# Block-diagonal score matmuls over 128 rows made into pairs over 64 rows

## The chip, the cores and the metric

The kernel runs on 1 core of one Trainium2 chip. The metric is the device time of one execution in microseconds (us); lower is better.

## What is computed

One gated cross-attention layer followed by a gated mixture of experts, for 8 batches of 256 queries and 512 keys, width 128, 16 heads of 8. Cut to what matters:

```python
q = (layernorm(x) @ Wq + bq)            # 8 x 256 x 128, 16 heads of 8
k = (ctx @ Wk + bk)                      # 8 x 512 x 128
v = (ctx @ Wv + bv)
scores = einsum('bhqd,bhkd->bhqk', q, k) / sqrt(8)
scores = where(mask == 0, -inf, scores)
x = x + tanh(g0) * (softmax(scores) @ v @ Wo + bo)
# then: layernorm, top 2 of 8 experts (silu(gate) * up, down), weighted sum, gated add to x
```

The mask drops the first 384 keys of every batch with these inputs, so the kernel takes its short path over the last 128 keys (one key tile, `nt == 1`, `depth == 2`).

## The kernel before

The kernel has a setup (layernorm, transposes, weight loads), the attention with the router (about 40 to 200 us of the profiled execution), a table of expert tiles, the experts (40 tiles of 128 records, about 230 to 323 us) and a last weighted sum. The change touches only the attention.

The attention handles one batch per iteration and is software pipelined by hand: `iteration` in each engine's function lists the steps, each with an offset in batches. Four heads form a group: a batch has four groups `j` of `G` = 4 heads. A head has 32 rows (`GR`): its 8 values three times (a high and a low part of the number, so that fp32r products come out exact enough) and a mask row. A group so fills 128 rows. To get four heads' scores out of one contraction over 128 rows, one operand is block diagonal: `kbd` holds for each head its 32 rows and zeros elsewhere, over 4 x 128 columns; `qbd` the same for the queries, over 4 x 256 columns.

- `by_query(v)` (L887): scores with the queries on the output's partitions, only for the row maxima. Two matmuls, one for each half of the 256 queries; each has 128 rows of `qd` as weights and streams the 512 columns of `kbd`, and each fills one PSUM bank of `s1_ps`. VectorE's `most` (L655) reduces both banks, 128x1024, to 8 maxima in `mraw`. The next `by_query` waits for that (`mx`).
- `turn_most` (L901) transposes the maxima; ScalarE copies them to `mT`.
- `by_key(m)` (L915, L918): scores with the keys on the partitions. For each half `a` of the four heads one matmul of 512 columns (weights `kd`, moving `qbd`) into one bank of `s2_ps`, then two matmuls of 256 columns that add the negated maxima (weights `sel`, moving `mT`). ScalarE's `exps` (L537) makes `pt` of both banks.
- `values(m)` (L934, L936): probabilities times values and denominators. Each instruction fills 32 output partitions (the profile writes 128*32), four of them side by side.

Other steps on TensorE: `q_project` (L852), `k_project` (L864, L865), `v_project` (L874), `project_out` (L943), `turn_rows` (L951), `logits` (L957), `rank` (L969 to L976). Other steps on VectorE: `q_split` (L616), `k_split` (L635), `v_out` (L645), `most_all` (L672 to L678), `divide` (L686, L688), `residual` (L697), `deviations` (L716 to L726, with a power on GpSimd, L470), `records` (L733 to L740), `choices`, `ranks`.

TensorE's order within an iteration (offset in batches in brackets): q_project 0 (2), rank (-2), by_key 0 (0), by_query 0 (1), q_project 1 (2), project_out (-1), by_key 1, values 0, v_project (1), by_query 1, k_project (2), by_key 2, values 1, by_query 2, turn_rows (-1), by_key 3, logits (-1), by_query 3, values 2, values 3, turn_most (1). `values 0` of a batch waits until `residual` has read the same PSUM bank.

Of the kernel before, what the change touches and what calls it, by code (L numbers as in the profile page):

```python
# [26 lines left out]
P = 128  # L27
# [3 lines left out]
G = 4  # L31
BL = H // G
GR = P // G
QT = SQ // P
# [21 lines left out]
def wait(eng, sem, value):  # L56

    if isinstance(value, int) and value <= 0:
        return
    eng.wait_ge(sem, value)  # L60


def build(nc, x, ctxT, mask, wq, bq, wk, bk, wv, bv, wo, bo, g, wr, wgate, wup, wdown, out):
    ctx = ExitStack()
    with ctx:
# [78 lines left out]
        def att(name, shape, dt=F32):  # L144
            return attention_memory.enter_context(nc.sbuf_tensor(name, shape, dt))
# [12 lines left out]
        mraw = att("mraw", [P, KT, QT, H])  # L158
# [35 lines left out]
        s1_ps = s_ps[:, 0:2, :]  # L194
        s2_ps = s_ps[:, 2:4, :].rearrange("p a b -> p (a b)")
# [152 lines left out]
        def attention(nt, depth):  # L348
            def part(tensor, at, shape):
                size = 1  # L350
                for s in shape:
                    size *= s
                v = tensor[:, at[0]:at[0] + size]
                at[0] += size
                letters = "abcde"[:len(shape)]
                if len(shape) > 1:
                    v = v.rearrange(f"p ({' '.join(letters)}) -> p {' '.join(letters)}",
                                    **{k: s for k, s in zip(letters[:-1], shape[:-1])})
                return v

            at = [0]
            qbd = part(arena_r, at, (depth, BL, G, SQ))
            kbd = part(arena_r, at, (2, BL, G, P))
            assert at[0] <= BD
            qd = part(arena_r, at, (depth, BL, SQ))
            kd = part(arena_r, at, (depth, nt, BL, P))
# [37 lines left out]
            def kbuf(u, kt):  # L404
                return u if nt == 1 else kt % 2

            def k_uses(at, kt):

                n, i, u = at
                return i + 1 if nt == 1 else n * (nt // 2) + (kt // 2 + 1)  # L410
# [177 lines left out]
            def vector_(dve):  # L588
# [59 lines left out]
                def most(at, v):  # L648

                    n = at[0]  # L650
                    kt, j = v // BL, v % BL
                    dve.wait_ge(T["s1"], n * U + (v + 1))
                    if v == 0:
                        wait(dve, T["mlo"] if nt == 1 else T["mall"], n)
                    dve.tensor_reduce(mraw[:, kt, :, j * G:(j + 1) * G],  # L655
                                      s1_ps[:, :, :].rearrange("p a (g k) -> p a g k", g=G),
                                      AX.X, ALU.max).then_inc(T["mx"], 1)

                def most_all(at):
# [143 lines left out]
                def general(at):  # L803
                    mask_rows(at)
                    ones_in(at)
                    q_split(at)
                    for kt in range(nt):
                        k_split(at, kt)
                        v_out(at, kt)
                        for j in range(BL):  # L810
                            most(at, kt * BL + j)
                    most_all(at)
                    divide(at)
                    residual(at)
                    sent_before(at)
                    for part_ in (deviations, records, logits_out, choices, ranks):
                        part_(at)

                def iteration(on, first):
                    on(2, mask_rows)  # L820
                    if first:
                        on(2, k_split, 0)
                    on(1, ones_in)
                    on(1, most, 0)
                    on(-1, residual)
                    on(-1, deviations)
                    on(-1, records)
                    on(1, v_out, 0)
                    on(1, most, 1)
                    on(2, q_split)  # L830
                    on(1, most, 2)
                    if not first:
                        on(2, k_split, 0)
                    on(-1, logits_out)
                    on(1, most, 3)
                    on(1, most_all)
                    on(-1, choices)
                    on(0, sent_before)
                    on(0, divide)
                    on(-1, ranks)  # L840
# [4 lines left out]
            def tensor_(pe):  # L845
# [31 lines left out]
                def by_query(at, v):  # L877

                    n, i, u = at
                    kt, j = v // BL, v % BL  # L880
                    if v == 0:
                        pe.wait_ge(T["q_spl"], n + 1)
                    if j == 0:
                        pe.wait_ge(k_bd[kbuf(u, kt)], k_uses(at, kt) * 64)
                    wait(pe, T["mx"], n * U + v)
                    for t in range(QT):
                        mmi = pe.matmul(s1_ps[:, t, :], qd[:, u, j, t * P:(t + 1) * P],  # L887
                                        kbd[:, kbuf(u, kt), j, :, :].rearrange("p g k -> p (g k)"), start=True,
                                        stop=True)
                    mmi.then_inc(T["s1"], 1)  # L890

                def turn_most(at):
# [11 lines left out]
                def by_key(at, m):  # L904

                    n, i, u = at
                    kt, j = m // BL, m % BL
                    if m == 0:
                        pe.wait_ge(q_bd[u], (i + 1) * 64)
                        pe.wait_ge(k_cp[u], (i + 1) * nt * 16)  # L910
                        pe.wait_ge(T["mT"], n + 1)
                    wait(pe, T["ex"], n * U + m)
                    for a in range(2):
                        o = s2_ps[:, a * 512:(a + 1) * 512]
                        pe.matmul(o, kd[:, u, kt, j, :], qbd[:, u, j, 2 * a:2 * a + 2, :].rearrange("p g q -> p (g q)"),  # L915
                                  start=True, stop=False, skip_group_check=True)
                        for gr in (2 * a, 2 * a + 1):
                            mmi = pe.matmul(o[:, (gr % 2) * SQ:(gr % 2 + 1) * SQ], sel[:, j * G + gr, :],  # L918
                                            mT[:, :], start=False, stop=(gr % 2 == 1), skip_group_check=True)
                    mmi.then_inc(T["s2"], 1)  # L920
# [59 lines left out]
                def general(at):  # L980
                    q_project(at, 0)
                    q_project(at, 1)
                    for kt in range(nt):
                        k_project(at, kt)
                        v_project(at, kt)
                        for j in range(BL):
                            by_query(at, kt * BL + j)
                    turn_most(at)
                    for m in range(U):
                        by_key(at, m)  # L990
                        if m:
                            values(at, m - 1)
                    values(at, U - 1)
                    project_out(at)
                    turn_rows(at)
                    logits(at)
                    rank(at)

                def iteration(on, first):
                    if first:  # L1000
                        on(2, k_project, 0)
                    on(2, q_project, 0)
                    on(-2, rank)
                    on(0, by_key, 0)
                    on(1, by_query, 0)
                    on(2, q_project, 1)
                    on(-1, project_out)
                    on(0, by_key, 1)
                    on(0, values, 0)
                    on(1, v_project, 0)  # L1010
                    on(1, by_query, 1)
                    if not first:
                        on(2, k_project, 0)
                    on(0, by_key, 2)
                    on(0, values, 1)
                    on(1, by_query, 2)
                    on(-1, turn_rows)
                    on(0, by_key, 3)
                    on(-1, logits)
                    on(1, by_query, 3)  # L1020
                    on(0, values, 2)
                    on(0, values, 3)
                    on(1, turn_most)
# [379 lines left out]
```

## Time and profile before

| | |
|---|---|
| device time, median of 3 runs | 345.04 us |
| the three runs | 345.63, 341.97, 345.04 us |
| profiled execution, first to last instruction | 342.2 us |
| TensorE busy in it | 237.9 us (70%) |
| VectorE busy | 210.2 us (61%) |
| ScalarE busy | 138.4 us (40%) |
| GpSimd busy | 116.9 us (34%) |

The profile records one execution. Its span, 342.2 us, is the time between its first and last instruction; no separate device time is recorded for that execution, and the span lies within the three timed runs. A matmul's duration includes its way through the array, so the busy time of TensorE overstates how long the array is occupied: what one matmul costs in a stream is read from the distance between starts.

### The profile page before, as it was taken

Reading aid. Unit: us, or ns where it says so; the run is one execution under the profiler, and the core shown is the slowest. Engines: PE = TensorE matmul, PEld = TensorE weight load, DVE = VectorE, ACT = ScalarE, POOL = GpSimd, SP = SyncE. Lnnn points to the kernel's source line nnn. Section 1 sums busy time; section 2 is a strip of 40 time slices with the busy share of each in tenths; the row PEclk is TensorE's granted clock in tenths of the full one; section 3 lists DMA queues with packets and bytes.
Section 4 is the critical chain, followed back from the end, with each engine's and each line's share of the span. In section 5 each row is a group of like instructions: output and inputs, shape, how many; then the busy total and the mean of one; then the engine's idle time right before and its main releaser. Section 6 shows DMA issues by size and latency. Waiting matters only on the chain. (4 is left out here: it accounts for less than half of the span.)

```text
span 342.2 us, 6686 instructions
## 1 busy us (share of the span) xinstructions
PE 237.9 (70%) x1761; PEld 192.1 (56%) x1762; DVE 210.2 (61%) x594; ACT 138.4 (40%) x290; POOL 116.9 (34%) x119
## 2 busy tenths in 40 slices
PE   0043677999998988899687430199898989899200
PEld 0033355777675756566455320099897979898100
DVE  7972254488879797989876747035454545454036
ACT  1020633666654645464434300244453535454034
POOL 9450000002062432516062456454343434344300
PEclk9999986999998999999999855569999999999955
DMA  6790234040504223140400001242121212110067
GB/s 196 219 294 23 61 69 122 10 114 19 126 32 106 50 72 84 39 115 31 123 33 7 26 25 37 49 86 69 48 65 47 62 54 55 54 23 12 11 174 195
DMA packets 33292, 25.97 MB, mean 76 GB/s; under 512 B 4557, under 2 KB 30288, under 8 KB 33264
## 3 DMA queue, kind: packets, MB, share of 16 engines
q1 hardware_dynamic: 30672, 20.83, 24.0%
q0 software_dynamic: 2592, 4.81, 4.4%
q8 instruction: 12, 0.20, 0.2%
q14 instruction: 16, 0.13, 0.2%
HBM read 11.38 MB, written 6.38 MB: 52 GB/s over the span
## 5 line engine op out<-in xcount | busy, mean ns | idle before, releaser
L1178 POOL DMA_INDIRECT places<-yrow,desti x40 | 38.8, 970 | 54.6 <-DVE yrow L1236 51.6
L470 POOL TENSOR_TENSOR rstd<-var,halves 128x2 f32<-128x2 f32 x8 | 5.7, 712 | 127.4 <-DVE var L726 127.4
L655 DVE TENSOR_REDUCE mraw<-s_ps 128x8 f32<-128x1024 f32 x32 | 39.0, 1220 | 15.1 <-PE s_ps L887 14.9
L1229 DVE TENSOR_TENSOR acts<-silu,s_ps 128x352 f32<-128x352 f32 x40 | 20.9, 521 | 37.3 <-ACT silu L1200 37.3
L1287 PE MATMUL k_ps<-wd_sb,actsT 128*128 x240 | 34.6, 280 | 5.7 <-ACT actsT L1206 3.3
L479 POOL DMA_INDIRECT lists<-hrec,rowi x32 | 34.6, 1081 | 11.0 <-issue 8.8
L537 ACT ACTIVATE pt<-s_ps 128x1024 f32<-128x1024 f32 x32 | 32.4, 1013 | 13.3 <-PE s_ps L918 13.3
L1287 PEld LDWEIGHTS k_ps<-wd_sb,actsT 128*128 128x128 f32 x240 | 29.9, 191 | 8.2 <-issue 8.0
L1200 ACT ACTIVATE silu<-s_ps 128x352 f32<-128x352 f32 x40 | 18.5, 463 | 30.9 <-PE s_ps L1263 30.9
L915 PE MATMUL s_ps<-arena_r 128*128 128x512 f32 x64 | 29.3, 458 | 1.5 <-ACT pt L537 1.2
L918 PEld LDWEIGHTS s_ps<-mT,sel 128*128 128x128 f32 x128 | 25.2, 197 | 3.2
L918 PE MATMUL s_ps<-mT,sel 128*128 128x256 f32 x128 | 26.4, 288 | 0.0
L887 PE MATMUL s_ps<-arena_r 128*128 128x512 f32 x64 | 23.7, 453 | 2.9 <-DVE mraw L655 1.7
L1263 PE MATMUL s_ps<-w_hi,x_hi 128*128 x80 | 23.9, 381 | 0.0
L934 PE MATMUL pv_ps<-pt,arena 128*32 128x256 f32 x256 | 21.1, 389 | 2.0 <-DVE xn L697 2.0
L1255 PE MATMUL q_ps<-ident,rec 128*128 128x128 f32 x40 | 11.7, 292 | 14.5 <-DMA rec<-lists 13.8
L852 PE MATMUL q_ps<-xnT,wq_sb 128*128 128x256 f32 (+1 forms) x64 | 19.9, 440 | 2.4 <-ACT q_t L511 2.1
L936 PE MATMUL pv_ps<-pt,arena 128*32 128x256 f32 x256 | 20.5, 379 | 0.0
L522 ACT ACTIVATE k_t<-k_ps,bk_sb 128x128 f32<-128x128 f32 x32 | 9.1, 367 | 27.8 <-PE k_ps L865 27.8
L1263 PE MATMUL s_ps<-w_lo,x_hi 128*128 x80 | 20.4, 337 | 0.0
L1272 PE MATMUL m_ps<-ident,acts 128*128 128x128 f32 x120 | 20.0, 276 | 0.0
L1263 PE MATMUL s_ps<-w_hi,x_lo 128*128 x80 | 19.9, 331 | 0.0
(153 smaller groups left out, 509.9 us busy)
## 6 DMA issues: line engine op xcount, KB each, us to landing
arena_r<-arena_r SPq DMA_DIRECT2D x32, 128.0 KB, 2.4
rec<-lists SPq DMA_DIRECT2D x40, 64.5 KB, 1.9
arena_r<-k_new SPq DMA_DIRECT2D x32, 64.0 KB, 2.0
arena_r<-k_new SPq DMA_DIRECT2D x8, 256.0 KB, 2.4
w_lo<-in_wgate SPq DMA_DIRECT2D x1, 1408.0 KB, 8.7
w_lo<-in_wup SPq DMA_DIRECT2D x1, 1408.0 KB, 12.6
wd_sb<-in_wdown SPq DMA_DIRECT2D x2, 512.0 KB, 12.7
x_sb<-places SPq DMA_DIRECT2D x4, 256.0 KB, 4.5
```

The source lines that it names most:

```text
L479: pool.indirect_dma_start(lists, bass.IndirectOffsetOnAxis(ap=rowi[:, u, t, k:k + 1], axis=0), hrec[:, u, t, k, :], None, bounds_check=BLA ...
L537: act.activation(pt[:, m % 2, :], s2_ps, ACT.Exp, scale=SCALE).then_inc(T["ex"], 1)
L655: dve.tensor_reduce(mraw[:, kt, :, j * G:(j + 1) * G], s1_ps[:, :, :].rearrange("p a (g k) -> p a g k", g=G), AX.X, ALU.max).then_inc(T["m ...
L887: mmi = pe.matmul(s1_ps[:, t, :], qd[:, u, j, t * P:(t + 1) * P], kbd[:, kbuf(u, kt), j, :, :].rearrange("p g k -> p (g k)"), start=True, ...
L915: pe.matmul(o, kd[:, u, kt, j, :], qbd[:, u, j, 2 * a:2 * a + 2, :].rearrange("p g q -> p (g q)"), start=True, stop=False, skip_group_chec ...
L918: mmi = pe.matmul(o[:, (gr % 2) * SQ:(gr % 2 + 1) * SQ], sel[:, j * G + gr, :], mT[:, :], start=False, stop=(gr % 2 == 1), skip_group_chec ...
L934: pe.matmul(pv_ps[o, 0:SQ], vn[:, u, kt, c:c + GR], r, start=(m == 0), stop=(m == U - 1), skip_group_check=True)
L936: mmi = pe.matmul(pv_ps[o, SQ:2 * SQ], dn[:, u, kt, j * GR:(j + 1) * GR], r, start=False, stop=(m == U - 1), skip_group_check=True)
L1178: pool.indirect_dma_start(places, bass.IndirectOffsetOnAxis(ap=desti[:, u:u + 1], axis=0), yrow[:, u, :], None, bounds_check=TOPK * NTOK - ...
L1229: dve.tensor_tensor(acts[:, v % 2, 0:F], silu[:, v % 2, :], s_ps[:, 2 * (v % 2) + 1, 0:F], ALU.mult).then_inc(E["acts"], 1)
L1263: mmi = pe.matmul(s_ps[:, 2 * (v % 2) + a, 0:F], xs[:, v % 2, :], ws[:, bass.ds(e, 1), a * F:(a + 1) * F].rearrange("p a f -> p (a f)"), s ...
L1287: mmi = pe.matmul(y_ps[:, 0:D], actsT[:, v % 2, c * P:(c + 1) * P], wd_sb[:, bass.ds(e, 1), c, :].rearrange("p a d -> p (a d)"), start=(c ...
```

## The change

`by_query` makes four matmuls of its two: for each half of the queries one over rows 0 to 63 (heads 0 and 1 of the group, 256 columns of `kbd`) and one over rows 64 to 127 (heads 2 and 3). The row half `h` chooses the PSUM bank, so that the two matmuls of a pair write different banks; in a bank stand then the two halves of the queries, and `most` reads the same 1024 elements a partition in another order. In `by_key` the matmul of half `a` contracts only the 64 rows that aren't zero, and the two of them now stand next to each other, ahead of the four `sel` matmuls. The numbers of instructions of `by_key`, the output sizes, the waits and the semaphores are as before.

```diff
-                    dve.tensor_reduce(mraw[:, kt, :, j * G:(j + 1) * G],
-                                      s1_ps[:, :, :].rearrange("p a (g k) -> p a g k", g=G),
+                    dve.tensor_reduce(mraw[:, kt, :, j * G:(j + 1) * G].rearrange("p t (h g) -> p t h g", h=2),
+                                      s1_ps[:, :, :].rearrange("p h (t g k) -> p t h g k", t=QT, g=2),
                                       AX.X, ALU.max).then_inc(T["mx"], 1)
...
                     for t in range(QT):
-                        mmi = pe.matmul(s1_ps[:, t, :], qd[:, u, j, t * P:(t + 1) * P],
-                                        kbd[:, kbuf(u, kt), j, :, :].rearrange("p g k -> p (g k)"), start=True,
-                                        stop=True)
+                        for h in range(2):
+                            r = slice(h * 64, (h + 1) * 64)
+                            mmi = pe.matmul(s1_ps[:, h, t * 2 * P:(t + 1) * 2 * P], qd[r, u, j, t * P:(t + 1) * P],
+                                            kbd[r, kbuf(u, kt), j, 2 * h:2 * h + 2, :].rearrange("p g k -> p (g k)"),
+                                            start=True, stop=True)
                     mmi.then_inc(T["s1"], 1)
...
                     for a in range(2):
                         o = s2_ps[:, a * 512:(a + 1) * 512]
-                        pe.matmul(o, kd[:, u, kt, j, :], qbd[:, u, j, 2 * a:2 * a + 2, :].rearrange("p g q -> p (g q)"),
+                        r = slice(a * 64, (a + 1) * 64)
+                        pe.matmul(o, kd[r, u, kt, j, :], qbd[r, u, j, 2 * a:2 * a + 2, :].rearrange("p g q -> p (g q)"),
                                   start=True, stop=False, skip_group_check=True)
+                    for a in range(2):
+                        o = s2_ps[:, a * 512:(a + 1) * 512]
                         for gr in (2 * a, 2 * a + 1):
```

## Rows read from the trace of the kernel before

**Rows 1.** Windows by stage: length, busy time of each engine, granted clock, DMA.

```profile
core 0: us, PE busy (x) PEld busy (x) DVE busy (x) ACT busy (x) POOL busy (x), PEclk, DMA share, GB/s
...
105.00:108.40 3.40, 1.83 (x15) 1.23 (x12) 3.04 (x16) 1.08 (x3) 0.00 (x0) 1.00 0.28 60
108.40:111.80 3.40, 3.40 (x11) 2.84 (x12) 3.26 (x10) 2.13 (x4) 0.00 (x0) 0.50 0.83 216
111.80:193.70 81.90, 68.75 (x616) 48.85 (x615) 66.35 (x182) 39.55 (x65) 34.16 (x30) 1.00 0.22 59
```

**Rows 2.** Who waited for whom, VectorE alone, in 75:171 us.

```profile
DVE mraw L655 <- PE s_ps L887: 3.3, 6, 0.7
```

**Rows 3.** The same view in 40:72 us.

```profile
DVE mraw L655 <- PE s_ps L887: 10.4, 6, 4.9
DVE arena L645 <- PE q_ps L874: 4.2, 2, 2.6
```

**Rows 4.** Timeline of one iteration: start, length, engine, line, operation, idle time before.

```profile
132.08 0.60 DVE L697 SCALAR_TENSOR_TENSOR xn<-pv_ps,tg,x_sb 128x128 f32 x2
...
132.74 0.66 PE L934 MATMUL pv_ps<-pt,arena 128*32 128x256 f32 x8 [0.89 <-DVE xn L697]
...
134.83 0.74 DVE L733 TENSOR_SCALAR hrec<-xn,mv,rstd 128x256 f32 x2 [0.83 <-POOL rstd L470]
...
136.04 1.21 DVE L655 TENSOR_REDUCE mraw<-s_ps 128x8 f32<-128x1024 f32 x1
...
137.17 1.27 DVE L616 SCALAR_TENSOR_TENSOR arena_r<-q_hi,split_q,q_t 128x1024 fp32r<-128x1024 f32 x1
...
139.14 1.22 DVE L655 TENSOR_REDUCE mraw<-s_ps 128x8 f32<-128x1024 f32 x1 [0.70 <-PE s_ps L887]
```

**Rows 5.** Timeline of TensorE in a stretch without a pause.

```profile
127.67 0.40 PE L918 MATMUL s_ps<-mT,sel 128*128 128x256 f32 x2
127.91 0.39 PE L915 MATMUL s_ps<-arena_r 128*128 128x512 f32 x1
128.14 0.40 PE L918 MATMUL s_ps<-mT,sel 128*128 128x256 f32 x2
128.37 0.63 PE L887 MATMUL s_ps<-arena_r 128*128 128x512 f32 x2
128.84 0.38 PE L852 MATMUL q_ps<-xnT,wq_sb 128*128 x1
```

**Rows 6.** Timeline of TensorE's matmuls and weight loads around 128*32 work.

```profile
137.35 0.44 PE L934 MATMUL pv_ps<-pt,arena 128*32 128x256 f32 x4
...
137.81 0.64 PE L936 MATMUL pv_ps<-pt,arena 128*32 128x256 f32 x8
...
138.37 0.73 PE L887 MATMUL s_ps<-arena_r 128*128 128x512 f32 x2
...
138.37 0.30 PEld L887 LDWEIGHTS s_ps<-arena_r 128*128 128x128 f32 x2 [0.41 <-issue]
...
140.22 0.53 PEld L957 LDWEIGHTS m_ps<-wr_sb,hT 128*128 128x128 f32 x4
...
140.70 0.71 PE L887 MATMUL s_ps<-arena_r 128*128 128x512 f32 x2
...
141.34 0.18 PEld L934 LDWEIGHTS pv_ps<-pt,arena 128*32 128x32 f32 x8 [0.36 <-issue]
```

**Rows 7.** One source line, VectorE's reduction of the scores, whole span.

```profile
L655 DVE TENSOR_REDUCE mraw<-s_ps x32: 1206/1224/1226, 42.5 to 176.6; 128x8 f32<-128x1024 f32 x32
```

**Rows 8.** Timeline at half clock: the pair of by_query, and the reduction that waits for it.

```profile
58.45 1.05 PE L887 MATMUL s_ps<-arena_r 128*128 128x512 f32 x2
...
59.54 1.22 DVE L655 TENSOR_REDUCE mraw<-s_ps 128x8 f32<-128x1024 f32 x1 [4.89 <-PE s_ps L887]
```

**Rows 9.** Timeline after the half-clock stretch of one iteration, and of the attention's end.

```profile
113.03 0.61 DVE L697 SCALAR_TENSOR_TENSOR xn<-pv_ps,tg,x_sb 128x128 f32 x2 [0.35 <-PE pv_ps L943]
...
189.83 0.17 DVE L748 TENSOR_SCALAR logit<-m_ps 128x16 f32<-128x16 f32 x1 [2.35 <-PE m_ps L957]
```

## Prediction

> **What bounds the kernel now.** I first read the windows by stage, to see where the change can act. In the long stretch of the attention at full clock, VectorE is busy 66.35 of 81.90 us, or 81%, and TensorE 68.75 us, but TensorE's figure overstates the array, since a matmul's record includes its way through it [rows 1]. So neither engine is plainly the bound, and the waits must tell. In the view of who waited for whom, VectorE waits for the change's own matmuls (L887) 3.3 us in six places between 75 and 171 us, never more than 0.7 us at a time [rows 2]; in the first stretch, while the pipeline fills, 10.4 us in six places, 4.9 us at the most [rows 3].
>
> Third, the timeline of one iteration shows how these waits come about. VectorE finishes `residual` at 132.68; `values 0` starts there, because it writes the bank that was just read [rows 4]. From there TensorE has work without a pause (`values 0`, `v_project`, `by_query 1`, `k_project`, `by_key 2`, `values 1`, `by_query 2`) until 139.10, where VectorE has waited 0.70 us for the last of these [rows 4, 6]. VectorE meanwhile did its own list of work up to 138.44, with one wait of 0.83 us for GpSimd's power. The rest of the iteration belongs to VectorE: it comes to the other three `by_query` results after they are there. So one iteration has a single section, some 6.4 us long, in which TensorE's speed decides. A faster TensorE gains there at most the 0.70 us, since VectorE's own list is next; a slower one loses its whole delay. That asymmetry is what the forecast rests on.
>
> **What the change takes away.** In a stream without a pause the two matmuls of `by_query` take from 128.37 to 128.84, 0.47 us, so 0.23 us for 512 columns; one 512-column matmul of `by_key` also takes 0.23 us (127.91 to 128.14) and two `sel` matmuls 0.24 us together [rows 5]. The changed `by_query` streams four times 256 columns. If the two row halves run side by side, that is two steps of about 0.12 us, 0.25 us with the start of the second partner: 0.22 us less. `by_key` then streams its two 512-column matmuls side by side: 0.23 us less. No row shows row halves side by side. The nearest are the 32-column matmuls of `values`: four of them, each 0.38 to 0.40 us long, fit in 0.44 us, so they start about 0.013 us apart though each streams 256 columns [rows 6]. They run side by side in the array, and I take it that row halves do. The other end is no overlap: then the change takes nothing away. A partial overlap lies between.
>
> The doubled weight loads in `by_query`: four loads in a row take 0.53 us with 0.19 us for one, so 0.113 us apart [rows 6]. Behind 256 columns (0.12 us) a load to the same row half is just hidden. If the loads of the two halves can't run side by side, four of them need 0.45 us and the gain of `by_query` is nothing; the loads of `values`, eight inside 0.18 us [rows 6], speak against that. I take the loads at zero when streaming, bound 0.22 us for each `by_query`.
>
> **What the change adds.** The array is now used in a third shape, and it has to change between shapes. What that costs I read where `values` meets full-array work. The last of the eight L936 matmuls starts at about 138.07 (137.81 + 0.64 - 0.38); the eight stand in two fours about 0.22 us apart, so its columns are in by 138.28. The weight load of L887 starts only at 138.37, after 0.41 us without any load, and its first columns come 0.11 us later, at 138.48: 0.20 us lost, where elsewhere the load is hidden behind the matmul before [rows 5, 6]. In the other direction the second L887 starts at 141.02 (140.70 + 0.71 - 0.40), is in by 141.25, and the load of L934 starts at 141.34 [rows 6]: 0.09 us and a short load, 0.13 us in all. A change between 128 and 64 rows is in no row. Its bounds are zero, if rows aren't part of what has to be drained, and 0.20 us; I take 0.20, because the loads involved are of 128 columns, as in the first case. The Trainium skill says in "TensorEngine Tiling (Array Packing)", section Key Properties, that a change of tiling mode drains TensorE while a change of tile within a mode doesn't. The pauses in [rows 6] agree for 32-column tiles; no run here shows it yet for 64-row tiles, and by that rule alone the sum would be the forecast's.
>
> In TensorE's order the shapes change 6 times an iteration before (around the three groups of `values`), and 18 times after: `by_key` goes in and out each time (its `sel` matmuls stay at 128 rows), `by_query` too, except where `values` stands beside it. Twelve more at 0.20 us are 2.4 us against 8 x 0.22 = 1.8 us saved, an iteration. TensorE so becomes slower by some 0.6 us an iteration, but most of it falls where TensorE waits anyway.
>
> **The section that decides.** Into `by_query 1`, out to `k_project`, into `by_key 2`, out to its `sel` part: four more changes, 0.80 us. The changes around `values` were there before. Saved: `by_query 1`, `by_key 2`, `by_query 2`, 0.66 us. Net +0.14 us, which adds to the 0.70 us wait.
>
> **The other part of TensorE's loop** (`by_key 0`, `by_query 0`, `q_project 1`, `project_out`) gets four changes and two savings, +0.36 us. `project_out` started at 129.74, and `residual` reads its result at 132.08, after a reduction that was itself due: over 1 us of cover, gone only at half clock [rows 4, 9].
>
> **VectorE's reduction** reads the same 1024 elements (1.22 us [rows 7]) by four strides and not two. The duration is that of 1024 elements with a fixed part; I take zero change, bounds -0.02 and +0.1 us for each of 32, the upper one an estimate of 8% on that row.
>
> **The sum**, made on the profiled execution. Steady part: four sections at +0.14, and the two places where VectorE waited for `by_query 0` or `by_query 3` (0.4 and 0.2 us) at +0.36 and +0.16: +1.1 us. Filling, 40 to 72 us: part of it runs at half clock, where the pair of `by_query` takes 1.05 us with its tail and not 0.63 [rows 5, 8], so 0.43 us for 512 columns; both savings and costs grow. Ahead of the wait of 4.89 us stand two savings (-0.86) and three changes (+1.05 if they scale by 1.75): +0.2; then +0.5 for the next stretch to `v_project` (L645 waits [rows 3]), +0.14 for a section, -0.3 for two `by_query` that stand alone after a pause, where the change of shape is hidden: +0.5. End, where `logits` stands at the end of TensorE's chain and VectorE waits 2.35 us [rows 9]: +0.2. Everything after 200 us is untouched. Sum +1.8 us: a span of 344.0 for 342.2. The median of the timed runs is 2.8 us over that span; the same sum on it gives 346.8 us.
>
> **Rivals.** (1) Changes of row shape cost nothing and the halves overlap. For it: pauses are shown only for 32-column tiles. Then each section saves 0.66 us against waits of 0.47 to 0.75 us, with the two single places 3.1 us of the 3.3; filling 2.4 us, end 0.9 us: -6.4, 338.6 us. (2) The halves don't overlap, or their weight loads don't, but the changes cost 0.20 us: the section loses 0.80 us, and this decides on the slow side as soon as the saving is under two thirds of what I take. Six places at about 0.8 (4.8 us), filling 2.2, end 1.0: +8.0, 353.0 us. Against it: `values` overlaps. (3) The clock. TensorE's granted clock fell to half for 3.4 us after a stretch in which it was busy only 1.83 of 3.40 us, in the middle of the attention [rows 1]. Such slack stands ahead of `by_key 0` in each iteration, and matmuls that run side by side leave the array shorter in use. If every iteration falls to half there, the cost is the 0.35 us that VectorE waited behind that stretch plus the doubled +0.36 us: 1.07 us an iteration, some 6 in addition to the forecast's +1.8: 352 us. Against it: of the iterations before one only fell. A half-clock stretch is 1.2 GHz where the rest is at 2.4 GHz, which the 1.05 against 0.63 us of the same pair show [rows 5, 8].
>
> **How the numbers follow.** Forecast 0.47, rival 1 0.21, rival 2 0.19, rival 3 0.13. A measurement of this kernel tells apart about 1%, 3.5 us. Faster by over 1%: rival 1 nearly whole, 0.20. Slower: rivals 2 and 3, less where they come halfway, with the forecast's upper bounds (a dearer reduction, +3 us): 0.31. Same 0.49. The range reaches both outer cases: 338 to 353.
>
> **What would show it.** Right: L887 as 64 x 128 with starts in pairs some 0.01 us apart; pauses of 0.3 to 0.4 us in the weight loads ahead of L887, L915 and L918; the waits of L655 for L887 a little longer than 3.3 us; L655 at 1.22 us. Wrong: starts 0.12 us or more apart (rival 2), loads of L918 under the L915 matmuls (rival 1), more rows at a clock of 0.50 between 75 and 190 us (rival 3), or an iteration that isn't set by the section at all.

## The result and the profile after

The changed kernel takes 345.86 us (median of 10 runs, 344.39 to 348.42), the kernel before 342.98 us beside it (10 runs, 341.74 to 345.63). The ratio is 1.0095, 95% interval 1.0058 to 1.0132: slower by 1%, 2.9 us between the medians and 3.3 us by the ratio. The prediction had 346.8 us for a base of 345.04 and so +1.8 us; the direction was right, its size little more than half of what came. All ratios here leave out runs that lie over 1.5% above the fastest of their kernel, which are three of the six of before_nowlow and two of the six of after_order.

The profiled execution of the changed kernel is one of its slower ones: it took 347.92 us at a mean granted clock of 0.866, where the medians are 345.86 us and 0.881. So the two profiles lie 4.0 us apart, 1.1 us more than the medians.

The page of the changed kernel: span, the busy line, and the granted clock in 40 slices.

```profile
span 346.2 us, 6814 instructions
...
PE 245.2 (71%) x1825; PEld 188.6 (54%) x1826; DVE 207.6 (60%) x594; ACT 138.5 (40%) x290; POOL 116.9 (34%) x119
...
PEclk9996665699999999999787965579999999999755
...
L655 DVE TENSOR_REDUCE mraw<-s_ps 128x8 f32<-128x1024 f32 x32 | 39.1, 1220 | 14.7 <-PE s_ps L889 14.7
```

L655 still takes 1.22 us. Its waits for `by_query` add up to 14.7 us over the whole span, where the kernel before has 14.9: 9.3 us while the pipeline fills, where it was 10.4 [rows 3], and 3.8 us between 75 and 171 us, where it was 3.3 [rows 2]:

```profile
DVE mraw L655 <- PE s_ps L889: 3.8, 6, 0.9
```

The timeline answers to [rows 4 to 6]: TensorE (PE), its weight loads (PEld), VectorE and GpSimd in one iteration. L918 is the 64-row pair of `by_key`, L923 its `sel` matmuls, L889 `by_query`.

```profile
134.87 0.66 PE L939 MATMUL pv_ps<-pt,arena 128*32 128x256 f32 x8 [0.92 <-DVE xn L697]
...
138.41 0.39 PE L865 MATMUL k_ps<-ident,mrows 128*128 128x128 f32 x2
...
138.72 0.19 PEld L918 LDWEIGHTS s_ps<-arena_r 64*128 64x128 f32 x2
138.72 0.50 PE L918 MATMUL s_ps<-arena_r 64*128 64x512 f32 x2
139.15 0.54 PEld L923 LDWEIGHTS s_ps<-mT,sel 128*128 128x128 f32 x4 [0.24 <-issue]
...
140.85 0.50 PE L889 MATMUL s_ps<-arena_r 64*128 64x256 f32 x4
...
141.40 1.23 DVE L655 TENSOR_REDUCE mraw<-s_ps 128x8 f32<-128x1024 f32 x1 [0.81 <-PE s_ps L889]
...
142.54 2.46 DVE L635 SCALAR_TENSOR_TENSOR k_new<-k_hi,split_k,k_t 128x512 fp32r<-128x512 f32 x1
142.74 1.70 POOL L488 TENSOR_TENSOR w_lo<-w_lo,w_hi  x1
...
145.00 1.21 DVE L655 TENSOR_REDUCE mraw<-s_ps 128x8 f32<-128x1024 f32 x1
```

Two 64-row matmuls of 512 columns (L918) lie within 0.50 us, and each of the two has a recorded duration of 0.50 us, so they start less than 0.01 us apart; their two weight loads lie within 0.19 us. The halves run side by side. `by_query` (L889) lies within 0.50 us where the old pair took 0.73 [rows 6]. The price of a change of shape is there too: the last L865 starts at 138.53 (138.41 + 0.39 - 0.27) and its 128 columns are in 0.11 us later, yet the load of L918 starts at 138.72; then its own 0.11 us. From `values 0` to the reduction of `by_query 2` the section is 141.40 - 134.87 = 6.53 us, where it was 139.14 - 132.74 = 6.40 [rows 4]. The forecast for it was +0.14.

So the prices of the pieces were right. The whole wasn't, and the starts of the eighth and the 28th of the 32 reductions (L655) show where. I divide each profiled execution there: before the eighth the pipeline fills, after the 28th it empties and the experts follow. The half-clock columns are the time at a granted clock of 0.50: from 36 us to the eighth reduction, from there to the 28th, and from the 28th to the last router logit (L748), with which the attention ends, at 203.5 us before and 206.8 us after.

| profiled execution | 8th L655 | 8th to 28th | 28th to last logit | last logit to end | half clock, filling | steady | emptying |
|---|---|---|---|---|---|---|---|
| before | 70.3 | 90.9 | 42.2 | 138.7 | 10.2 | 3.4 | 9.7 |
| changed | 72.6 | 90.8 | 43.4 | 139.4 | 23.9 | 0 | 18.0 |
| difference | +2.3 | -0.1 | +1.2 | +0.7 | +13.7 | -3.4 | +8.3 |

The steady part, for which the forecast had +1.1 us, is as long as before. But the kernel before had 3.4 us of half clock in it [rows 1]; at full clock throughout, three kernels with parts of the change or none (q_only, k_only and before_fill, below) take 90.4 to 90.5 us, so that the changed kernel's 90.8 is 0.3 to 0.4 us more. The filling (forecast +0.5) cost 2.3 us and the emptying (+0.2) 1.2 us, and in both TensorE was at half clock for longer. The last 0.7 us stand behind the attention, in work that the change doesn't touch; what they come from stays open. The views below, windows of the kernel before and then of the changed one, give the clock; it is the column ahead of the DMA share. The last line of each is the emptying.

```profile
36.00:72.00 36.00, 27.57 (x163) 19.55 (x162) 17.41 (x26) 16.39 (x31) 0.00 (x0) 0.86 0.26 64
72.00:192.00 120.00, 105.95 (x908) 76.60 (x904) 99.42 (x265) 62.96 (x107) 42.43 (x38) 0.99 0.27 69
...
161.24:203.50 42.26, 27.07 (x243) 18.18 (x232) 29.98 (x101) 13.44 (x19) 15.94 (x16) 0.88 0.15 40
```

```profile
36.00:72.00 36.00, 29.12 (x142) 19.19 (x142) 15.19 (x22) 15.03 (x30) 0.00 (x0) 0.67 0.25 62
72.00:192.00 120.00, 107.57 (x927) 71.49 (x927) 98.96 (x261) 60.86 (x104) 39.24 (x35) 0.94 0.26 68
...
163.34:206.80 43.46, 31.32 (x252) 19.07 (x244) 27.94 (x101) 13.45 (x19) 15.97 (x16) 0.79 0.15 39
```

Who waited for whom in the changed kernel, 36 us and on (the first two lines, 40:72 us) and in the emptying (175:205 us): `v_out` waits 8.0 us for `v_project`, at most 5.3 us at a time, where it was 4.2 and 2.6 us [rows 3]; `logits_out` at most 4.5 us where it was 2.35 [rows 9], though its waits in the emptying add up to nearly the same, 5.0 us where they were 4.6.

```profile
DVE mraw L655 <- PE s_ps L889: 9.3, 6, 4.9
DVE arena L645 <- PE q_ps L874: 8.0, 2, 5.3
...
DVE logit L748 <- PE m_ps L962: 5.0, 2, 4.5
```

### The profile page after: what moved, and what is told of

It is laid out like the page before. It is cut to its first block and busy times, and to the rows that moved or that the text cites. A ratio compares the mean times of both kernels' runs of the same rounds, so it can differ in the third digit from the quotient of the medians.

```text
span 346.2 us, 6814 instructions
## 1 busy us (share of the span) xinstructions
PE 245.2 (71%) x1825; PEld 188.6 (54%) x1826; DVE 207.6 (60%) x594; ACT 138.5 (40%) x290; POOL 116.9 (34%) x119
## 5 line engine op out<-in xcount | busy, mean ns | idle before, releaser
L655 DVE TENSOR_REDUCE mraw<-s_ps 128x8 f32<-128x1024 f32 x32 | 39.1, 1220 | 14.7 <-PE s_ps L889 14.7
L923 PE MATMUL s_ps<-mT,sel 128*128 128x256 f32 x128 | 25.8, 327 | 0.0
L852 PE MATMUL q_ps<-xnT,wq_sb 128*128 128x256 f32 (+1 forms) x64 | 21.9, 474 | 2.6 <-ACT q_t L511 2.2
L939 PE MATMUL pv_ps<-pt,arena 128*32 128x256 f32 x256 | 22.4, 412 | 1.9 <-DVE xn L697 1.9
L923 PEld LDWEIGHTS s_ps<-mT,sel 128*128 128x128 f32 x128 | 18.9, 207 | 8.8 <-issue 8.8
L1260 PE MATMUL q_ps<-ident,rec 128*128 128x128 f32 x40 | 11.5, 288 | 14.7 <-DMA rec<-lists 14.0
L941 PE MATMUL pv_ps<-pt,arena 128*32 128x256 f32 x256 | 21.9, 403 | 0.0
L1200 ACT ACTIVATE x_hi<-q_ps 128x128 fp32r<-128x128 f32 x40 | 11.1, 278 | 21.6 <-PE q_ps L1260 21.6
L1211 ACT ACTIVATE actsT<-m_ps 128x384 f32<-128x384 f32 x40 | 19.4, 486 | 0.8 <-PE m_ps L1277 0.8
```

The lines of the kernel that those rows point to most:

```text
L655: dve.tensor_reduce(mraw[:, kt, :, j * G:(j + 1) * G].rearrange("p t (h g) -> p t h g", h=2), s1_ps[:, :, :].rearrange("p h (t g k) -> p t ...
L852: mmi = pe.matmul(q_ps[:, (j % 2) * SQ:(j % 2 + 1) * SQ], wq_sb[:, j, :], xnT[:, bass.ds(n * SQ, SQ)], start=True, stop=True)
L939: pe.matmul(pv_ps[o, 0:SQ], vn[:, u, kt, c:c + GR], r, start=(m == 0), stop=(m == U - 1), skip_group_check=True)
L941: mmi = pe.matmul(pv_ps[o, SQ:2 * SQ], dn[:, u, kt, j * GR:(j + 1) * GR], r, start=False, stop=(m == U - 1), skip_group_check=True)
```

## The experiments

Two theories were put on record. Price: each change of array shape costs 0.20 us, each pair gives back 0.22 us, and that explains the result. Clock: what goes beyond that comes from TensorE being at half clock for longer.

**One half of the change at a time.** `q_only` has the changed `by_query` and reduction with the old `by_key`; `k_only` the reverse.

> Only by_query is made of 64-row pairs (and its reduction reads the new order); by_key is as before. Price theory (0.20 us for each change of array shape, 0.22 us saved for each pair): six more changes an iteration, 1.2 us, against 0.88 us; in the section that decides two changes against two savings, -0.04 us. Steady part unchanged to 0.3 us in all, filling and end +0.5 us: ratio to before 1.000 to 1.003. Clock theory (the excess of the change over the forecast comes from a longer half-clock stretch while the pipeline fills, wherever the array is used more briefly): half-clock time between 36 and 72 us above the 10.2 us of before, ratio 1.004 or more.

> Only by_key is changed (64-row pair, then four sel matmuls). Price theory: eight more changes, 1.6 us, against 0.92 us an iteration; in the deciding section +0.18 us, so L655 waits about 0.7 us longer between 75 and 171 us, filling and end +1 us: ratio 1.003 to 1.006, the dearer half of the change. Clock theory: the two halves of the change don't add up; each shows the excess only if its filling stretch falls to half clock for longer than before.

Measured: q_only 1.0034 (1.0012 to 1.0057), k_only 1.0026 (0.9999 to 1.0053). Both lie just outside what the price theory had (1.000 to 1.003, and 1.003 to 1.006), and neither half alone is clearly the dearer one. In the view of waits, L655 waited for by_query 2.6 us between 75 and 171 us in q_only and 4.0 us in k_only, where it was 3.3 us [rows 2]: less than before where the section gets -0.04 us, 0.7 us more where it gets +0.18, as the price theory has it. But the steady part was 90.5 us in both, against 90.9 before: the waits changed and the iterations didn't. Half clock in the filling was 10.2 and 6.8 us, no more than before, and the eighth reduction came at 68.9 and 68.4 us. With the 10.2 us that the kernel before has too, q_only was there 1.4 us sooner than it: the sum of half-clock time doesn't set the length of the filling alone. The emptying took 43.1 and 43.5 us up to the last logit, with 15 us of half clock in each. The sum of the two ratios, 0.6%, is below the 0.95% of the whole, within their intervals.

**Keeping TensorE busy while the pipeline fills.** Matmuls whose result is never read go ahead of the steps where TensorE waits, in the first two iterations; on the kernel before and on the changed one.

```diff
+                def keep_busy(at, times):
+                    n = at[0]
+                    if isinstance(n, int) and n < 2:
+                        for _ in range(times):
+                            pe.matmul(pv_ps[:, :], sel[:, 0, :], sel[:, 0:4, :].rearrange("p g k -> p (g k)"),
+                                      start=True, stop=True)
...
+                    on(2, keep_busy, 3)
                     on(2, q_project, 0)
```

> The kernel before, with matmuls added whose result is never read (3 to 6 of 512 columns ahead of each step of TensorE's where it waits, in the first two iterations only), so that TensorE isn't idle while the pipeline fills. If idle time there brings the half clock: no granted clock of 0.50 between 40 and 62 us, the wait of 4.9 us for by_query falls to about 3, and the time by 2 to 4 us. If the half clock has another cause: clock rows as before and the time up by up to 2 us, the length of the added matmuls that stick out.

> The changed kernel with the same added matmuls. Clock theory: it gains more than the kernel before does (13.6 us of half clock in its filling stretch against 10.2), and ends within 1 us of before_fill. Price theory: what the shape changes cost stays at full clock, so it ends 1 to 2 us behind before_fill.

Measured: before_fill 0.9944 (0.9919 to 0.9969), 340.63 us; after_fill 0.9993 (0.9973 to 1.0014), 342.01 us. The windows of 36 to 72 us, first before_fill, then after_fill:

```profile
36.00:72.00 36.00, 34.32 (x219) 25.93 (x218) 19.61 (x29) 18.33 (x35) 0.00 (x0) 1.00 0.30 74
```

```profile
36.00:72.00 36.00, 34.55 (x234) 24.23 (x233) 19.80 (x30) 17.92 (x36) 0.00 (x0) 1.00 0.30 75
```

Both are at full clock throughout, with TensorE busy 34 us of 36 where it was 28 or 29. The eighth reduction comes at 67.9 and 67.6 us: with the clock equal, the filling of the changed kernel is no longer than that of before. The two kernels are 1.4 us apart (medians of 12 runs) where they were 2.9 us, and their median clocks are now equal, 0.910. So about half of the result goes with the filling's clock; the other half stays when the clocks are equal; both theories hold a part. Where those 1.4 us stand the profiles don't tell: the profiled after_fill is the slowest of its 12 runs (343.98 us, clock 0.899). In it the clock fell for 6.8 us in the steady part, which took 91.9 us where before_fill's took 90.4. Its emptying had 18.3 us of half clock and took 43.3 us, before_fill's 11.6 and 42.2.

**Why the steady part didn't move.** L635 (`k_split`) follows the reduction of `by_query 2`. In the iteration of [rows 4] it began at 140.28, and in the changed kernel's at 142.54. Beside it GpSimd works on `w_low` (L488). The timeline of the kernel before:

```profile
140.28 2.57 DVE L635 SCALAR_TENSOR_TENSOR k_new<-k_hi,split_k,k_t 128x512 fp32r<-128x512 f32 x1
140.58 1.72 POOL L488 TENSOR_TENSOR w_lo<-w_lo,w_hi  x1
```

There L635 ends 0.55 us after w_low does (142.85, 142.30), in the changed kernel 0.56 us after (145.00, 144.44), though it had 0.1 us less for itself. The same 0.56 us stand in all 35 places of the kept traces where the two overlap. Where L635 ends is thus set by w_low: from the end of the fifth L635 to that of the eighth, three iterations, q_only, k_only, before_fill, before_order (below) and the changed kernel take 55.8 us, all five within 0.05 us, whatever `by_query` made VectorE wait. The kernel before takes 56.25, as the half clock of [rows 1] falls there. The changed kernel loses its 0.3 to 0.4 us before that: from the eighth L655 to the end of the fifth L635, the first that overlaps w_low, it takes 34.99 us, and before_fill, q_only, k_only and the kernel before take 34.58 to 34.70.

To test it I left `w_low` out of the attention, so that the low parts of the expert weights aren't taken off and the experts' sums are others.

```diff
                     on(-2, send)
-                    on(-1, w_low)
```

> The kernel before without GpSimd's w_low in the attention (the low parts of the expert weights are not taken off, so the experts' sums are not the reference's). Theory now: in the steady part L635 takes 2.4 to 2.8 us and not 0.74 because w_low (L488) runs beside it, and so ends with w_low, whenever it began; that took up the extra wait of the changed kernel. Without w_low L635 should take 0.75 us each time, an iteration should be up to 1.8 us shorter, some 8 to 11 us in all. Rival: L635 is long for another reason (its inputs), and nothing changes.

> The changed kernel, w_low left out in the same way. If w_low hid the cost of the shape changes, the steady part (from the eighth L655 to the 27th) is now 0.1 to 0.2 us an iteration longer than that of before_nowlow, 0.5 to 1 us in all, where with w_low the two were 90.7 and 90.9 us. Rival: the steady parts stay equal, since VectorE's own list is what bounds them.

Measured: before_nowlow 0.9687 (0.9612 to 0.9761), after_nowlow 0.9895 (0.9852 to 0.9938). The runs of before_nowlow spread from 329.25 to 336.75 us; the median of all six, 334.53, is 7.3 us below the kernel before, a little less than the 8 to 11 us expected, and 3.6 us below that of after_nowlow. One source line, L635's counterpart, in before and then in before_nowlow (min/median/max in ns):

```profile
L635 DVE SCALAR_TENSOR_TENSOR k_new<-k_hi,split_k,k_t x8: 741/1636/2794, 36.5 to 158.7; 128x512 fp32r<-128x512 f32 x8
```

```profile
L634 DVE SCALAR_TENSOR_TENSOR k_new<-k_hi,split_k,k_t x8: 740/743/750, 36.0 to 150.4; 128x512 fp32r<-128x512 f32 x8
```

Without w_low this instruction (now L634) is 0.74 us each time, and the steady part 84.9 us, 6 us shorter: w_low beside L635 bounded the iteration. With it gone the changed kernel's steady part is 85.3 us. The difference of 0.4 us has the sign I expected and less than the 0.5 to 1 us I expected; in one execution of each that isn't proof of its size. That the L655 of the kernel before now also waits for `by_query 3` (0.35 us in that iteration, 0.26 in the changed one) may be why; not tested. The two profiles lie 6.4 us apart, more than the medians, and the greatest part of that is in the filling: half clock 0 against 20.5 us, eighth reduction at 66.7 against 71.2 us.

**Fewer changes of shape.** `by_key` can stay at 64 rows throughout. `mraw` is stored so that the maxima of heads 0 and 1 of each group come to rows 0 to 15 of `mT` and those of heads 2 and 3 to rows 64 to 79; `sel` has its ones there, and the four `sel` matmuls are two pairs.

```diff
-                        for gr in (2 * a, 2 * a + 1):
-                            mmi = pe.matmul(o[:, (gr % 2) * SQ:(gr % 2 + 1) * SQ], sel[:, j * G + gr, :],
-                                            mT[:, :], start=False, stop=(gr % 2 == 1), skip_group_check=True)
+                    for c in range(2):
+                        for a in range(2):
+                            r = slice(a * 64, (a + 1) * 64)
+                            mmi = pe.matmul(s2_ps[:, a * 512 + c * SQ:a * 512 + (c + 1) * SQ],
+                                            sel[r, j * G + 2 * a + c, :], mT[r, :], start=False, stop=(c == 1),
+                                            skip_group_check=True)
```

The second kernel, sel_pairs_order, also moves two steps of TensorE's:

```diff
-                    if not first:
-                        on(2, k_project, 0)
                     on(0, by_key, 2)
+                    if not first:
+                        on(2, k_project, 0)
...
-                    on(-1, logits)
                     on(1, by_query, 3)
+                    on(-1, logits)
```

> The changed kernel with by_key wholly in the 64-row shape: the maxima of heads 0 and 1 of each group stand in rows 0 to 15, those of heads 2 and 3 in rows 64 to 79, and the four sel matmuls are two pairs over 64 rows. Price theory: by_key loses one change of shape (0.20 us) and 0.24 us of sel streaming, 0.44 us each, 1.8 us an iteration of TensorE; the deciding section is 0.30 us shorter than before the change. Time 1 to 3 us below the changed kernel, ratio to before 0.998 to 1.004. Clock theory: TensorE, in use still more briefly, gets more half clock, and the gain is under 1 us.

> sel_pairs with two steps moved so that 64-row steps stand together: k_project behind by_key 2 and not ahead of it, logits behind by_query 3. Three more changes of shape go (0.6 us an iteration, two of them outside the deciding section). Price theory: 0.5 to 1.5 us below sel_pairs, ratio to before 0.994 to 1.001. Rival: later k_project and logits cost VectorE and ScalarE as much, and it equals sel_pairs or is slower.

Measured: sel_pairs 0.9970 (0.9945 to 0.9995), 340.79 us; sel_pairs_order 0.9893 (0.9851 to 0.9935), 338.95 us. Both are faster than the kernel before, and by more than the price theory had (0.998 to 1.004, and 0.994 to 1.001), although the two moves save two changes of shape and not the three that I had counted. The steady parts are 88.7 and 85.3 us. TensorE and its loads in sel_pairs_order, `by_key 3` and `by_query 3`:

```profile
136.82 0.42 PEld L931 LDWEIGHTS s_ps<-mT,sel 64*128 64x128 f32 x4
137.05 0.40 PE L931 MATMUL s_ps<-mT,sel 64*128 64x256 f32 x4
137.17 0.30 PEld L897 LDWEIGHTS s_ps<-arena_r 64*128 64x128 f32 x4
137.29 0.39 PE L897 MATMUL s_ps<-arena_r 64*128 64x256 f32 x4
```

No pause stands ahead of these loads any more; eight matmuls of 256 columns (`sel`, then `by_query`) start between 137.05 and 137.41. VectorE and GpSimd in the same iteration:

```profile
136.54 0.74 DVE L638 SCALAR_TENSOR_TENSOR k_new<-k_hi,split_k,k_t 128x512 fp32r<-128x512 f32 x1
...
137.36 1.70 POOL L491 TENSOR_TENSOR w_lo<-w_lo,w_hi  x1
```

`k_split` (here L638) is now over 0.08 us before w_low begins, and lasts 0.74 us; in none of the eight iterations do the two overlap. In sel_pairs they overlap in three; in this one it began 0.61 us ahead of w_low and lasted 2.89 us:

```profile
137.64 2.89 DVE L638 SCALAR_TENSOR_TENSOR k_new<-k_hi,split_k,k_t 128x512 fp32r<-128x512 f32 x1
...
138.25 1.71 POOL L491 TENSOR_TENSOR w_lo<-w_lo,w_hi  x1
```

So the gain of sel_pairs_order isn't the sum of saved pauses: the shorter section carries `k_split` past a collision.

**Is it the order alone?** The same two moves on the kernel before and on the changed one:

> The kernel before with the two steps moved as in sel_pairs_order (k_project behind by_key 2, logits behind by_query 3), no 64-row work. Price theory: the moved steps save only changes of shape, of which there are none here in those places, so the time is that of before or slightly more, ratio 0.998 to 1.006. Rival: the new order itself gave sel_pairs_order its gain (by_query 2 no longer waits for k_project, so L635 ends before w_low begins): ratio below 0.995.

> The changed kernel with the same new order and the sel matmuls at 128 rows. Price theory: two changes of shape fewer an iteration in k_project's and logits' places, 0.4 us on TensorE, mostly hidden; ratio to before 1.002 to 1.008. Rival (order): well below 1, near sel_pairs_order.

Measured: before_order 1.0071 (1.0035 to 1.0106), after_order 1.0111 (1.0021 to 1.0200). The order alone costs 0.7%. Both ratios are a little above what I had allowed (on the changed kernel the moves save one change of shape, not two), and in before_order `k_split` still lasts 2.5 to 2.8 us in its last four instances. The gain needs the pairs. The two profiles also answer a question about the emptying: they have nearly the same half clock in it, 11.5 and 11.2 us, and it takes 42.5 us in before_order and 41.9 in after_order. At equal clock the 64-row pairs made it no longer, in one execution of each.

**The collision and the clock by themselves.** `before_wlow_first` swaps the two lines of GpSimd's iteration (`w_low` ahead of `send`); `order_fill` is sel_pairs_order with the added matmuls.

> The kernel before with GpSimd's w_low ahead of the scatter and not behind it, nothing left out. If w_low beside L635 costs about 1 us an iteration, as before_nowlow showed, then w_low beside the records (L733) may cost less, since there VectorE is idle for GpSimd anyway: ratio 0.98 to 0.995, and L635 at 0.74 us. Rival: it now delays L733 to L645 or the scatter by its 1.7 us, and the time is as before or longer.

> sel_pairs_order with the added matmuls of before_fill. The half clock of the filling stretch (13.7 us of it in 40 to 62 us in sel_pairs_order) should go, worth the 1.9 us of before_fill or more: ratio to before 0.980 to 0.986. If the half clock only moves to a later place, the gain is under 1 us.

Measured: before_wlow_first 0.9943 (0.9904 to 0.9982), at the weak end of what I expected: L635 takes 0.74 to 0.75 us everywhere and the steady part is 87.1 us, 3.8 us shorter, but from the 28th reduction to the end it takes 2.4 us longer. order_fill 0.9886 (0.9854 to 0.9919), 337.91 us, the fastest kernel here that computes the reference, and not distinguishable from sel_pairs_order. The first expectation fell: its filling had no half clock (eighth reduction 68.5, not 70.2 us), but the steady part of the profiled execution had 6.8 us of it and took 87.2 us for 85.3, with one `k_split` beside w_low again (1.68 us). There the half clock came later, as the rival had it, and as in after_fill.

**The clock over many runs.** Each run has its mean granted clock. Medians: before 0.902 (35 runs), q_only 0.899, k_only 0.895, changed 0.881 (10 runs), sel_pairs 0.873, sel_pairs_order 0.883, after_order 0.886, before_order 0.902, before_fill 0.910, after_fill 0.910, order_fill 0.893. The changed kernel's difference of 0.021 over 345 us is some 14 us more at half clock. So the longer half clock is no accident of one execution, but its size is: the two profiles differ by 26 us. The kernels with both parts in pairs and no added matmuls have the lowest clocks, and each of the three with added matmuls is above its counterpart.

## Why the prediction was right, and where it wasn't

- **Overlap of the row halves, 0.22 us a pair, from the 32-column matmuls of `values`:** right. Both matmuls and both loads run side by side, and `by_query` is 0.23 us shorter (0.50 for 0.73).
- **A change of shape at 0.20 us:** right for 64-row tiles: 0.09 us until the load starts, 0.11 us for the load. What the Trainium skill says of the drain in "TensorEngine Tiling (Array Packing)", section Key Properties, which the prediction cited, agrees with these pauses too.
- **Eighteen changes an iteration:** miscounted. In the order of the changed kernel there are 20, so 14 more than before and not twelve: eight by `by_key`, six by `by_query`. At 0.20 us they cost TensorE 2.8 us against the 1.8 us saved. The count in the section that decides (four) was right, and the sum for the time used the sections, not this total.
- **The section, +0.14 us:** right, 0.13 measured.
- **"A slower one loses its whole delay", and so +1.1 us in the steady part:** this step failed. The steady part changed by -0.1 us, or by +0.3 to 0.4 us against kernels that were at full clock in it. In the iterations from the fifth L635 on VectorE's next instruction after the wait, L635, ends 0.56 us after GpSimd's w_low and not a fixed time after its own start, and so took up the longer wait (0.81 us for 0.70 in the iteration shown). I had counted its 2.57 us as VectorE's own work, when the same instruction takes 0.74 us in the filling. before_nowlow shows that w_low is the reason for the second duration.
- **Filling +0.5, end +0.2:** mis-sized; the profiled executions show +2.3 us, and +1.9 us from the 28th reduction to the end, of which 1.2 in the attention. With the clock full in both (the two kernels with added matmuls) the filling is 67.6 against 67.9 us, so the shape changes cost nothing visible there, and what is left is the clock. The emptying was longer by 1.1 to 1.8 us in the three pairs of profiles where the changed kernel had 7 to 9 us more of half clock in it, and not longer in the one pair where it had as much (before_order and after_order). That speaks for the clock there too; no run held it equal on purpose.
- **The luck in it:** two errors stand against each other, +1.1 us that for the most part didn't come and the clock's share of the filling and the emptying, which no term of the sum had. By the two kernels with added matmuls 1.4 us remain at equal clock, close to the +1.8, but no profile shows that they stand where the sum had put them.
- **Rival 3, the clock:** its mechanism was real, its place wrong. I put it ahead of `by_key 0` in every iteration, for +6 us. In the steady part of the changed kernel the clock never fell (in after_fill it did, for 6.8 us); it fell longer where it had fallen before, in the filling and in the emptying.
- **Rivals 1 and 2** fell with the pauses and the overlap in the timeline.
- **The number:** 346.8 against 345.86 us looks closer than it is. The base moved from 345.04 (3 runs) to 342.98 us (10 runs); against the base, +1.8 stood for +2.9 to +3.3 us.

## What to carry to other kernels

Row-tiled pairs paid here where they stood next to each other: count the changes of array shape around them (0.20 us each here) against the columns saved, and bring the neighbours into the same shape before judging; with the `sel` matmuls in pairs too and two steps moved, 0.95% slower became 1.07% faster, a part of it because `k_split` then ended ahead of w_low. Before a wait is added to a chain, look whether the instruction behind it has one duration or two in the trace (0.74 and 2.5 us here): two meant here that something else set its end, so that delays vanished in it and savings jumped. And look at the mean granted clock of all runs: the kernels in which TensorE does the same work in pairs, with waits around it, had the lower clock here, and matmuls added in the waits raised it. That the shorter use of the array is the reason is argued from this, not shown by itself.

## What the runs showed of the hardware

- Two matmuls on rows 0 to 63 and 64 to 127 with different banks: 512 columns each in fp32r within 0.50 us, each recorded at 0.50 us; their weight loads within 0.19 us.
- A change between 128-row and 64-row tiles at full clock: the next weight load starts 0.09 us after the last columns are in, and its 0.11 us aren't hidden. Between 64-row matmuls in a row there is no such pause.
- VectorE's L635 (two operands of 512 elements from SBUF) beside GpSimd's L488: L635 ends 0.56 us after L488 in all 35 places where they overlap, though by itself it takes 0.74 us. In 33 of them it began 0.1 to 0.6 us before L488; in the other two (after_fill, order_fill) it began 0.73 and 0.59 us after it. L488 takes 1.65 to 1.73 us with or without it. The Trainium skill, "SBUF — State Buffer", section Who interferes with whom, says that a VectorE instruction with two inputs in SBUF contends with a GpSimd instruction that reads SBUF, since its second input comes through the shared read interface, and that the order of issue decides who blocks. The contention agrees. The order doesn't, by the recorded starts: VectorE was first 33 times and still waited. When each really began to read no trace shows, and GpSimd's spans are rough.
- After TensorE ran with pauses its clock was granted at 0.50 (1.2 of 2.4 GHz) again and again while the pipeline filled: 10.2 us of it before, 23.9 us in the changed kernel, none with the pauses filled (there it fell later, for 6.8 us in the steady part, in the profile of after_fill).

The overlap in after_fill, where GpSimd began first:

```profile
119.82 1.70 POOL L488 TENSOR_TENSOR w_lo<-w_lo,w_hi  x1
...
120.55 1.53 DVE L635 SCALAR_TENSOR_TENSOR k_new<-k_hi,split_k,k_t 128x512 fp32r<-128x512 f32 x1
```
